# Six layers of windowed attention and feed-forward on one core: rotary tables once per layer, scores for the maxima by head pairs, the feed-forward two bodies behind, the output projection in halves

## The chip, the core and the metric

One NeuronCore of a Trainium2 chip runs the whole program. The metric is the device time of one execution in microseconds (us); where kernels are compared, it is the median of several executions. Engines: PE (TensorE), DVE (VectorE), ACT (ScalarE), POOL (GpSimd) and SP, whose queue only issues DMAs. They run side by side and are tied by semaphores; each takes its own instructions in order.

## The reference, cut

Four sequences of 512 tokens and 128 features pass a global attention block, and then six layers of local attention and a gated feed-forward:

```python
x = x + global_attention(layernorm(x))          # 16 heads of 8, causal, linear bias
for i in range(6):
    t = shift_tokens(x)                         # upper 64 features from the token before
    q, k, v = split(t @ Wqkv[i], 3)             # 16 heads of 64
    q = l2norm(q) * qs;  k = l2norm(k) * ks
    q = q * cos * scale + rotate_half(q) * sin * scale
    k = k * cos / scale + rotate_half(k) * sin / scale
    x = local_attention(q, k, v) @ Wo[i] + x    # windows of 32, each sees the one before
    xn = layernorm(shift_tokens(x)) * g + b
    a, gate = split(xn @ W1[i] + b1, 2)         # 128 -> 2 x 341
    x = (a * gelu(gate)) @ W2[i] + b2 + x
```

## The kernel before

**Setup, about 370 us.** Constants are loaded, and the global attention runs in 16 groups of four heads (`scores_by_query`, `scores_by_key`, `attend_global`). A dictionary `EXTRA` puts extra matmuls, whose result nobody reads (`extra`, L635), ahead of some projections: 33 in one burst in group 2, then one at a time.

**Layers.** A *body* is one sequence in one layer: 24 bodies, `g` from 0 to 23, all of them but the first and last in a hardware loop on PE. A body has four *groups* of four heads; `n = 4 * g + grp` counts them. Features lie on the partitions and 512 tokens along the free axis. The PSUM is eight banks of 128x512 float32; `ring[0]` is banks 0 and 1, and so on. Banks 0 to 3 hold scores (one head each) and then the attended values (0, 1) and the sums of probabilities (2); banks 4 to 7 hold the projection of q (4, 5) and k (6, 7), the norms, and every small result beside them.

The work is pipelined by hand. While group n is attended, group n+1 is projected:

- PE, per group: `max_scores(n)` (bf16 scores whose row maxima are wanted; L823 masks, L830 products), `project` q of n+1 (L599 to L601, three matmuls for each product, since weights and inputs are split into two parts), `turn_max(n)` (L839), `project` k, `turned_scores(n)` (L847, L854, L861), `norm2` (L803) of q, `attend` phase 0 (L890 sums, L903), `norm2` of k, `attend` phase 1 (L894 and L896 sums, L901) and phase 2 (L901, L903).
- DVE: `maxima` (L1417), `times_tables` for q and k (L1396: four products of 128x512 each with a rotary table, scaled by a per-feature factor in the same instruction), `final` q and k (L1407), `normalise_out` (L1426).
- ACT: `square` q (L1134), `max_row` (L1159), `square` k, `exps` (L1166), `rnorm` (L1140, L1143), `invert_sums` (L1173, L1175).
- POOL: `sum_squares` (L495), `rotate` (L499).

Between these lie the value tiles of the next half (`value_tile`), the output projection (`out_proj`, L912, eight matmuls into bank 7, four of them at the start of the next body) and the feed-forward of the body before (`f = g - 1`): `mid` (L1433), `shift_tokens`, `mean`, `centre`, `var` in group 0; `norm_ffn` (L1443 to L1448), `up` 0 to 2 and `gelus` in group 1; `up` 3 to 5 and `value` (L1456) in group 2; `down` (L941) and `residual` (L1464) in group 3. `shifted_input` on POOL (L504 to L516) prepares the next body's input in group 2. The order on each engine is the order of the code; waits by semaphore counts do the rest. `max_scores(n)` waits for both `final`s of n and for `normalise_out(n-1)`, because they share banks 0 and 1.

## Time and profile before

| | |
|---|---|
| median of 3 runs | 2258.26 us (2240.14 to 2293.06) |
| the profiled execution | 2272.05 us, of which the span is 2270.2 us |
| PE busy | 2037.3 us (90%) |
| DVE, ACT, POOL busy | 1482.4, 1164.2, 1113.8 us |
| mean granted TensorE clock | 0.952 of full speed |
| start of `mid` (L1433), first and last | 467.5 and 2237.4 us, 24 of them |

The profile is of one execution. The span runs from its first to its last instruction, and 1.9 us of the time lie around it. One body takes about 77.5 us.

### The profile page before, as it was taken

How to read it: one execution, taken by the hardware profiler on the slowest of the kernel's cores; microseconds unless marked ns; L12 is line 12 of the kernel's file. 1: busy time of each engine (PE TensorE's matmuls, PEld its weight loads, DVE VectorE, ACT ScalarE, POOL GpSimd, SP SyncE). 2: the span in 40 equal slices, each digit the busy share in tenths (PEclk: the TensorE clock that was granted, in tenths of full speed). 3: DMA queues.
4: the chain of work that ended last, by engine and by line, in shares of the span. 5: the costliest groups of instructions: out<-in, count | busy, mean ns of one | idle time of the engine just before them, and what ended most of it. 6: DMA issues, size and time to landing. Idle time of an engine off the chain costs nothing.

```text
span 2270.2 us, 97105 instructions
## 1 busy us (share of the span) xinstructions
PE 2037.3 (90%) x43820; PEld 1267.6 (56%) x43820; DVE 1482.4 (65%) x1808; ACT 1164.2 (51%) x1689; POOL 1113.8 (49%) x969
## 2 busy tenths in 40 slices
PE   2999997899999999999999999999999999999996
PEld 1444444565565566556555655565566555555663
DVE  4443543776676677667766866686677667766772
ACT  1443543564465455545545654565455545554661
POOL 5222312544484545675444845455655358544540
PEclk9985956999999999999999999999999999999998
DMA  4000000000010000010000100000000001000000
GB/s 134 5 1 1 2 2 1 3 3 3 3 30 13 13 3 3 11 31 13 3 3 3 30 12 13 3 3 17 26 13 3 3 3 30 12 7 3 3 3 20
DMA packets 43024, 27.94 MB, mean 12 GB/s; under 512 B 12036, under 2 KB 40834, under 8 KB 42498
## 3 DMA queue, kind: packets, MB, share of 16 engines
q1 hardware_dynamic: 42626, 21.55, 3.4%
q8 instruction: 382, 6.26, 1.1%
q14 instruction: 16, 0.13, 0.0%
HBM read 20.49 MB, written 1.05 MB: 9 GB/s over the span
## 4 chain that ended last, share of the span: by engine, by line
PE 55%; DVE 14%; issue 8%; POOL 1%; ACT 1%; DVEq 0%; ACTq 0%; POOLq 0%
PE ring L912 8%; PE ring L803 6%; PE ring L599 6%; PE ring L854 5%; PE ring L601 4%; PE ring L600 4%; PE ring L901 4%; PE ring L903 3%; PE ring L941 3%; DVE parts_sb L1446 2%; DVE o_feat L1426 2%; PE ring L830 2%; DVE by_cos L1396 2%; DVE by_sin L1396 2%; PE ring L823 2%
## 5 line engine op out<-in xcount | busy, mean ns | idle before, releaser
L495 POOL TENSOR_TENSOR sq_sum<-sq 128x512 f32<-128x512 f32 x192 | 245.1, 1278 | 760.1 <-ACT sq L1134 720.5
L499 POOL TENSOR_TENSOR by_cos<-by_cos,by_sin 128x1024 f32<-128x1024 f32 x192 | 460.9, 2422 | 0.0
L1134 ACT ACTIVATE sq<-ring 128x1024 f32<-128x1024 f32 x192 | 196.7, 1025 | 399.0 <-PE ring L601 399.0
L1407 DVE SCALAR_TENSOR_TENSOR fin<-r_norm,by_cos 128x1024 f32<-128x1024 f32 x192 | 328.4, 1723 | 48.5 <-ACT r_norm L1143 45.3
L1396 DVE SCALAR_TENSOR_TENSOR by_cos<-ring,scales,rot_sb 128x512 f32<-128x512 f32 x384 | 269.8, 745 | 90.6 <-ACT sq L1134 90.6
L1417 DVE TENSOR_REDUCE neg_max<-ring 128x8 bf16<-128x768 f32 x192 | 175.6, 960 | 217.5 <-PE ring L830 217.5
L599 PE MATMUL ring<-parts_sb,w_hi 128*128 128x512 f32 (+1 forms) x528 | 243.8, 462 | 38.4 <-DVE x_mid L1433 19.1
L1396 DVE SCALAR_TENSOR_TENSOR by_sin<-ring,scales,rot_sb 128x512 f32<-128x512 f32 x384 | 269.0, 743 | 0.0
L803 PE MATMUL ring<-sq_sum,wide_sb 128*128 128x512 f32 x384 | 217.3, 648 | 3.6 <-DVE by_sin L1396 3.1
L1166 ACT ACTIVATE probs_t<-ring 128x768 f32<-128x768 f32 x192 | 145.3, 809 | 137.4 <-PE ring L861 137.4
L601 PE MATMUL ring<-parts_sb,w_lo 128*128 128x512 f32 (+1 forms) x528 | 210.7, 399 | 0.0
L901 PE MATMUL ring<-probs_t,v_sb 64*32 64x96 f32 x6144 | 206.4, 248 | 4.5 <-issue 0.8
L600 PE MATMUL ring<-parts_sb,w_hi 128*128 128x512 f32 (+1 forms) x528 | 210.4, 398 | 0.0
L1321 DVE TENSOR_REDUCE row_max<-ring 128x2 f32<-128x256 f32 (+3 forms) x128 | 104.2, 824 | 149.7 <-PE ring L662 149.1
L1140 ACT ACTIVATE r_norm<-ring,wide_sb 128x512 f32<-128x512 f32 x192 | 132.4, 689 | 134.0 <-PE ring L803 134.0
L903 PE MATMUL ring<-probs_t,v_sb 64*32 64x96 f32 (+1 forms) x6144 | 191.8, 241 | 0.3
L854 PE MATMUL ring<-fin 32*64 32x96 f32 x12288 | 181.2, 252 | 10.3 <-issue 10.3
L854 PEld LDWEIGHTS ring<-fin 32*64 32x64 f32 x12288 | 172.1, 131 | 20.1 <-issue 15.8
L912 PE MATMUL ring<-o_feat,wo_sb 128*128 128x512 f32 x384 | 178.9, 598 | 4.0 <-issue 3.3
L901 PEld LDWEIGHTS ring<-probs_t,v_sb 64*32 64x32 f32 x6144 | 148.3, 105 | 54.9 <-issue 46.7
L903 PEld LDWEIGHTS ring<-probs_t,v_sb 64*32 64x32 f32 x6144 | 141.2, 106 | 18.7 <-issue 18.7
L1152 ACT ACTIVATE v_sb<-ring 128x512 f32<-128x512 f32 x192 | 111.3, 592 | 78.1 <-PE ring L601 71.0
(173 smaller groups left out, 3597.1 us busy)
## 6 DMA issues: line engine op xcount, KB each, us to landing
w_raw<-in_L_ffn_Wqkv SPq DMA_DIRECT2D x48, 192.0 KB, 2.8
wo_sb<-in_L_ffn_Wo SPq DMA_DIRECT2D x48, 64.0 KB, 2.0
w_raw<-in_L_ffn_W SPq DMA_DIRECT2D x6, 341.0 KB, 3.4
rot_sb<-in_rotary SPq DMA_DIRECT2D x1, 1024.0 KB
out<-x_tok SPq DMA_DIRECT2D x16, 64.0 KB, 1.6
by_cos<-in_masks SPq DMA_DIRECT2D x1, 896.0 KB
state<-in_blocks SPq DMA_DIRECT2D x1, 768.0 KB
w_sb<-in_L_ffn_W SPq DMA_DIRECT2D x6, 128.0 KB
```

Of the source, the lines that this page charges most:

```text
L495: pool.tensor_tensor(sq_sum[:, i, :], sq[:, i, 0, :], sq[:, i, 1, :], ALU.add).then_inc(s_ss[i], 1)
L499: pool.tensor_tensor(rotated[:, i, :, :], by_cos[:, i, :, :], by_sin[:, i, :, :], ALU.add).then_inc(s_rot[i], 1)
L599: pe.matmul(dst, lh, rh, start=True, stop=False)
L600: pe.matmul(dst, lh, rl, start=False, stop=False)
L601: return pe.matmul(dst, ll, rh, start=False, stop=True)
L803: pe.matmul(bank[4 + 2 * i], head_ones, sq_sum[:, i, :], start=True, stop=True).then_inc(s_n2[i], 1)
L854: pe.matmul(bank[r][half(e), c * REACH:(c + 1) * REACH], k_fin[head_rows(r), x, WINDOW + at:WINDOW + at + HALF_P], q_fin[head_rows(r), x, ...
L901: mm = pe.matmul(dst, w, p, start=(phase == 1 and i == 0), stop=True, skip_group_check=True)
L903: mm = pe.matmul(dst, w, p, start=(phase == 0 and i == 0), stop=True, skip_group_check=True)
L912: mm = pe.matmul(bank[7], wo_sb[:, a, :], o_feat[:, a, :], start=(a == 0), stop=(a == 2 * GPB - 1))
L1396: one = dve.scalar_tensor_tensor(out=dst, in0=bank[4 + 2 * i + x], scalar=scales[:, i, factor, bass.ds(l, 1)], in1=table, op0=ALU.mult, op ...
L1407: dve.scalar_tensor_tensor(out=dst, in0=r_norm[:, i, :].unsqueeze(1).to_broadcast([P, 2, TOK]), scalar=NORM_CAP, in1=rotated[:, i, :, :], ...
```

## The change

1. `layer_tables` (new, ACT): once per layer and for q and for k, the two rotary tables are multiplied with the per-feature factors into a new buffer `tabs`. `times_tables` then has two products of 128x1024 in place of four scaled ones of 128x512. `rotate` becomes two instructions of 128x512, crossed between the halves. ACT's loop is over layers of four bodies.
2. `max_scores` is called by head pairs: first heads 2 and 3 (banks 2 and 3), which wait for the Ln of the sums and no longer for `normalise_out`, then heads 0 and 1. In groups 0, 1 and 3 a value tile stands between. `maxima` follows in the same order. `max_row` moves from ACT to DVE, behind `maxima`.
3. The feed-forward is spread over two bodies: body g has `mid`, `mean`, `centre`, `var`, `norm_ffn` of `f = g - 1` (groups 0 to 3) and `up`, `gelus`, `value`, `down`, `residual` of `old = g - 2` (groups 0 to 2). Banks change accordingly.
4. `out_proj` is done in halves: parts 0 to 3 in group 3 of the body, added to the state by `first_half` (DVE, new), parts 4 to 7 in group 0 of the next body, added by `mid`. `x_mid` is no longer used in the layers; all lies in `state`.
5. The sums of probabilities are done tile by tile (16 matmuls of 96 columns for each half of the partitions in place of 4 of 384, and of 4 of 288 and 4 of 64), so that each of the three phases of `attend` has 16 matmuls on the upper and 16 on the lower half of the rows, four by four.
6. The burst in the setup has 75 extra matmuls in place of 33 (`EXTRA[(2, 0)]`). The epilogue has the rest of the last two feed-forwards.

The core of the diff:

```diff
             def rotate(n, i):
                 pool.wait_ge(s_tab[i], n + 1)
-                pool.tensor_tensor(rotated[:, i, :, :], by_cos[:, i, :, :], by_sin[:, i, :, :], ALU.add
+                pool.tensor_tensor(rotated[:, i, 0, :], by_cos[:, i, 0, :], by_sin[:, i, 1, :], ALU.add)
+                pool.tensor_tensor(rotated[:, i, 1, :], by_cos[:, i, 1, :], by_sin[:, i, 0, :], ALU.add
                                    ).then_inc(s_rot[i], 1)
...
                             pool.wait_ge(s_rot[1], n + 2)
                     if grp == 2 and not last:
-
                         pool.wait_ge(s_p[1], GPB * (g + 1))
                         pool.wait_ge(s_v, V_HALF * (2 * g + 2))
-                        shifted_input(g + 1, 1 if first else g)
+                        shifted_input(g + 1, 1 if age < 2 else g - 1)
...
+            def max_scores(n, pair):
+                if pair == 1:
+                    pe.wait_ge(s_fin[0], n + 1)
+                    pe.wait_ge(s_fin[1], n + 1)
+                    if not (isinstance(n, int) and n == 0):
+                        pe.wait_ge(s_lns, n)
+                elif not (isinstance(n, int) and n == 0):
                     pe.wait_ge(s_nrm, n)
+                heads = range(2 * pair, 2 * pair + 2)
                 for b in range(2):
                     for e in range(2):
-                        for r in range(GROUP):
+                        for r in heads:
                             pe.matmul(bank[r][half(e), 0:NEAR], eye_half[head_rows(r), b, :],
                                       (near_first, near_mask)[e][head_rows(r), b, :], start=(b == 0), stop=False)
                 for c in range(CHUNKS):
                     for x in range(2):
                         for e in range(2):
-                            for r in range(GROUP):
+                            for r in heads:
                                 at = HALF_P * (2 * c + e)
                                 mm = pe.matmul(bank[r][half(e), c * REACH:(c + 1) * REACH],
                                                upper_half(q_fin[head_rows(r), x, at:at + HALF_P]),
...
-            def attend_half(grp, x, e, r):
+            def attend_part(grp, x, e, dst, fresh):
                 for i in range(CHUNKS):
-                    at = HALF_P * (2 * i + e)
+                    tile = 2 * i + e
+                    at = HALF_P * tile
                     q = min(REACH, TOK - at)
-                    first = (GROUP * grp + r) * DIM_HEAD + x * HALF_HEAD
-                    yield (bank[x][head_rows(r), at:at + q], v_sb[half(e), i, first:first + HALF_HEAD],
-                           probs_t[half(e), r, i * REACH:i * REACH + q])
-
...
-                    for dst, w, p in even[i] if even else ():
-                        mm = pe.matmul(dst, w, p, start=(phase == 1 and i == 0), stop=True, skip_group_check=True)
-                    for dst, w, p in odd[i] if odd else ():
-                        mm = pe.matmul(dst, w, p, start=(phase == 0 and i == 0), stop=True, skip_group_check=True)
+                even, odd = ((2, 0), (1, 2), (0, 1))[phase]
+                fresh = ((True, True), (True, False), (False, False))[phase]
+                steps = list(zip(attend_part(grp, even, 0, bank[even], fresh[0]), attend_part(grp, odd, 1, bank[odd], fresh[1])))
+                for at in range(0, len(steps), GROUP):
+                    for side in range(2):
+                        for step in steps[at:at + GROUP]:
+                            dst, w, p, start = step[side]
+                            mm = pe.matmul(dst, w, p, start=start, stop=True, skip_group_check=True)
                 mm.then_inc((s_half, s_sums, s_o)[phase], 1)
 
-            def out_proj(f, parts):
...
+            def body(g, age=2, last=False):
+                f, old = g - 1, g - 2
                 for grp in range(GPB):
                     n = GPB * g + grp
                     nxt = not (last and grp == GPB - 1)
                     gn, grp_n = (g, grp + 1) if grp + 1 < GPB else (g + 1, 0)
-                    max_scores(n)
+                    if grp == 2 and age > 1:
+                        pe.wait_ge(f_he, NF * g - NF - 1)
+                    max_scores(n, 1)
+                    if grp == 0:
+                        pe.wait_ge(s_ln[1], n + 1)
+                        pe.wait_ge(s_ve, V_HALF * (2 * g + 1))
+                        value_tile(g, 1, 0, 6)
+                    if grp == 1:
+                        if age > 0:
+                            pe.wait_ge(f_mid, g)
+                        value_tile(g, 1, 2, 7)
+                    if grp == 3 and nxt:
+                        pe.wait_ge(s_ln[1], n + 1)
+                        pe.wait_ge(s_xs, g + 2)
+                        value_tile(g + 1, 0, 0, 6)
+                    max_scores(n, 0)
                     if nxt:
-                        q_bank_free(n + 1, g, grp, first)
+                        q_bank_free(n + 1, g, grp, age)
                         project(n + 1, gn, grp_n, 0)
-                    if ffn and grp == 0:
-                        out_proj(f, range(4, 8))
                     turn_max(n)
                     if nxt:
-                        k_bank_free(n + 1, g, grp, first)
+                        k_bank_free(n + 1, g, grp, age)
                         project(n + 1, gn, grp_n, 1)
                     turned_scores(n)
                     if nxt:
+                        pe.wait_ge(s_tab[0], n + 2)
+                    if grp == 0 and age > 1:
+                        up(old, 0)
+                    if grp == 1 and age > 0:
+                        mean(f)
+                    if grp == 2 and age > 1:
+                        up(old, 5)
+                    if grp == 3 and nxt:
+                        value_tile(g + 1, 0, 1, 5)
+                    if nxt:
                         norm2(n + 1, 0)
-                    if ffn and grp == 0:
-                        mean(f)
+                    attend(n, g, grp, 0)
+                    if grp == 0:
+                        pe.wait_ge(s_ln[0], n + 2)
+                        value_tile(g, 1, 1, 4)
                     if grp == 1:
-                        value_tile(g, 1, 2, 5)
-                    if ffn and grp == 2:
-                        up(f, 3)
-                    if ffn and grp == 3:
-                        down(f)
-                    attend(n, g, grp, 0)
+                        pe.wait_ge(s_ln[0], n + 2)
+                        value_tile(g, 1, 3, 4)
+                    if grp == 2 and age > 0:
+                        pe.wait_ge(s_ln[0], n + 2)
+                        var(f)
+                    if grp == 3 and nxt:
+                        pe.wait_ge(s_ln[0], n + 2)
+                        value_tile(g + 1, 0, 2, 4)
                     if nxt:
                         norm2(n + 1, 1)
+                    if grp == 0 and age > 0:
+                        out_proj(f, 1, 0)
+                    if grp == 1 and age > 1:
+                        up(old, 3)
+                    if grp == 3:
+                        if last:
+                            pe.wait_ge(f_x, g)
+                        out_proj(g, 0, 0)
                     attend(n, g, grp, 1)
-                    if grp == 1:
-                        value_tile(g, 1, 3, 7)
-                    if ffn and grp == 2:
-                        up(f, 4)
+                    if grp == 0 and age > 0:
+                        out_proj(f, 1, 1)
+                    if grp == 1 and age > 1:
+                        up(old, 4)
+                    if grp == 2 and age > 1:
+                        down(old, (0, 1))
                     if grp == 3:
-                        out_proj(g, range(0, 2))
+                        out_proj(g, 0, 1)
                     attend(n, g, grp, 2)
-                    if grp == 0:
-                        if ffn:
-                            var(f)
-                        pe.wait_ge(s_ln[0], n + 2)
-                        value_tile(g, 1, 0, 4)
-                        value_tile(g, 1, 1, 7)
-                    if grp == 1 and ffn:
-                        pe.wait_ge(s_ve, V_HALF * (2 * g + 2) - 1)
-                        up(f, 0)
-                        pe.wait_ge(s_ve, V_HALF * (2 * g + 2))
-                        up(f, 1)
-                        pe.wait_ge(s_ln[0], n + 2)
-                        up(f, 2)
-                    if grp == 2 and ffn:
-                        pe.wait_ge(s_ln[0], n + 2)
-                        up(f, 5)
+                    if grp == 2 and age > 1:
...
+            def layer_tables(l, i):
+                if not (isinstance(l, int) and l == 0):
+                    act.wait_ge(s_tab[i], GPB * SEQS * l)
+                for part, x, factor in ((0, 0, 0), (0, 1, 1), (1, 0, 0), (1, 1, 2)):
+                    one = act.activation(tabs[:, i, part, x, :], rot_sb[:, 2 * i + part, :], ACT.Identity,
+                                         scale=scales[:, i, factor, bass.ds(l, 1)])
+                one.then_inc(s_lt[i], 1)
+
...
             def times_tables(n, l, i):
                 dve.wait_ge(s_sq[i], n + 1)
+                if l is not None:
+                    dve.wait_ge(s_lt[i], l + 1)
                 if not (isinstance(n, int) and n == 0):
                     dve.wait_ge(s_rot[i], n)
                     dve.wait_ge(s_fin[i], n)
-                cos, sin = rot_sb[:, 2 * i, :], rot_sb[:, 2 * i + 1, :]
-                for dst, x, factor, table in ((by_cos[:, i, 0, :], 0, 0, cos), (by_cos[:, i, 1, :], 1, 1, cos),
-                                              (by_sin[:, i, 0, :], 1, 2, sin), (by_sin[:, i, 1, :], 0, 0, sin)):
-                    one = dve.scalar_tensor_tensor(out=dst, in0=bank[4 + 2 * i + x],
-                                                   scalar=scales[:, i, factor, bass.ds(l, 1)], in1=table,
-                                                   op0=ALU.mult, op1=ALU.mult)
-                one.then_inc(s_tab[i], 1)
+                dve.tensor_tensor(by_cos[:, i, :, :], ring[2 + i][:], tabs[:, i, 0, :, :], ALU.mult)
+                dve.tensor_tensor(by_sin[:, i, :, :], ring[2 + i][:], tabs[:, i, 1, :, :], ALU.mult).then_inc(s_tab[i], 1)
 
...
-            def normalise_out(n, g, grp):
+            def max_row(n):
+                dve.wait_ge(s_tm, n + 1)
+                if not (isinstance(n, int) and n == 0):
+                    dve.wait_ge(s_st, n)
+                dve.tensor_copy(neg_row[:, 0:TOK], bank[3]).then_inc(s_nm, 1)
+
+            def normalise_out(n, grp):
                 dve.wait_ge(s_sum, n + 1)
                 dve.wait_ge(s_o, n + 1)
-                if grp == 0 and g is not None:
-                    dve.wait_ge(f_wo, g)
                 dve.tensor_tensor(o_feat[:, 2 * grp:2 * grp + 2, :], ring[0][:],
                                   inv_sums[:].unsqueeze(1).to_broadcast([P, 2, TOK]), ALU.mult).then_inc(s_nrm, 1)
 
+            def first_half(g):
+                at = (g % SEQS) * TOK
+                dve.wait_ge(f_wa, g + 1)
+                dve.tensor_tensor(state[:, bass.ds(at, TOK)], bank[7], state[:, bass.ds(at, TOK)], ALU.add
+                                  ).then_inc(f_part, 1)
+
             def mid(f):
-                dve.wait_ge(f_wo, f + 1)
-                dve.wait_ge(f_x, f + 1)
                 at = (f % SEQS) * TOK
-                dve.tensor_tensor(x_mid[:], bank[7], state[:, bass.ds(at, TOK)], ALU.add).then_inc(f_mid, 1)
+                dve.wait_ge(f_wb, f + 1)
+                dve.wait_ge(f_part, f + 1)
+                dve.tensor_tensor(state[:, bass.ds(at, TOK)], bank[7], state[:, bass.ds(at, TOK)], ALU.add
+                                  ).then_inc(f_mid, 1)
 
             def centre(f):
...
                     maxima(n)
-                    if ffn and grp == 0:
-                        mid(f)
+                    max_row(n)
                     if nxt:
                         times_tables(n + 1, l, 0)
                         times_tables(n + 1, l, 1)
-                    if ffn and grp == 0:
+                    if grp == 1 and age > 0:
                         centre(f)
-                    if ffn and grp == 1:
-                        norm_ffn(f)
-                    if ffn and grp == 3:
-                        residual(f)
-                    if ffn and grp == 2:
-                        value(f, 0)
+                    if grp == 2 and age > 1:
+                        value(old, 2)
                     if nxt:
                         final(n + 1, 0)
-                    if ffn and grp == 2:
-                        value(f, 1)
+                    if grp == 1 and age > 1:
+                        value(old, 0)
+                    if grp == 3 and age > 0:
+                        norm_ffn(f)
                     if nxt:
                         final(n + 1, 1)
-                    normalise_out(n, None if first else g, grp)
-                    if ffn and grp == 2:
-                        value(f, 2)
+                    if grp == 0 and age > 0:
+                        mid(f)
+                    if grp == 1 and age > 1:
+                        value(old, 1)
+                    if grp == 3:
```

## Rows read from the trace of the kernel before

**Rows 1.** Page before: TensorE clock granted in 40 slices of the span, in tenths

```profile
PEclk9985956999999999999999999999999999999998
```

**Rows 2.** Windows of one body, its four groups: length, each engine's busy us, PEclk

```profile
1313.10:1334.30 21.20, 19.38 (x430) 12.03 (x438) 13.27 (x15) 9.88 (x15) 8.51 (x7) 1.00 0.10 28
1334.30:1351.20 16.90, 15.91 (x419) 10.76 (x415) 14.60 (x16) 11.99 (x18) 7.68 (x4) 1.00 0.01 3
1351.20:1367.80 16.60, 14.57 (x413) 9.88 (x413) 14.05 (x16) 10.17 (x14) 11.43 (x9) 1.00 0.02 4
1367.80:1390.80 23.00, 21.96 (x489) 13.79 (x489) 13.68 (x15) 10.26 (x15) 12.22 (x8) 1.00 0.10 28
```

**Rows 3.** Timeline of PE, same body: start, us, operation, [idle before <-releaser]

```profile
1313.14 0.53 PE L823 MATMUL ring<-mask_sb 32*64 32x384 bf16 x16 [0.93 <-issue]
...
1320.88 0.47 PE L599 MATMUL ring<-parts_sb,w_hi 128*128 128x512 f32 x1 [0.84 <-DVE x_mid L1433]
...
1324.57 0.62 PE L854 MATMUL ring<-fin 32*64 32x96 f32 x34 [0.44 <-issue]
...
1351.22 0.53 PE L823 MATMUL ring<-mask_sb 32*64 32x384 bf16 x16 [0.68 <-DVE o_feat L1426]
...
1354.23 0.40 PE L839 MATMUL ring<-mask_sb,neg_max 128*128 128x128 bf16 x4 [0.24 <-DVE neg_max L1417]
...
1367.84 0.53 PE L823 MATMUL ring<-mask_sb 32*64 32x384 bf16 x16 [1.65 <-DVE o_feat L1426]
```

**Rows 4.** Timeline of PE, group 2: products for the maxima, then the projection of q

```profile
1351.54 0.76 PE L830 MATMUL ring<-fin 32*64 32x96 bf16 x64
1352.36 0.47 PE L599 MATMUL ring<-parts_sb,w_hi 128*128 128x512 f32 x1
1352.67 0.40 PE L600 MATMUL ring<-parts_sb,w_hi 128*128 128x512 f32 x1
1352.91 0.39 PE L601 MATMUL ring<-parts_sb,w_lo 128*128 128x512 f32 x1
```

**Rows 5.** Timeline of PE, groups 2 and 3: the attention's phases and the down-projection

```profile
1364.39 0.29 PE L901 MATMUL ring<-probs_t,v_sb 64*32 64x96 f32 x4
...
1365.27 0.46 PE L599 MATMUL ring<-parts_sb,w_hi 128*85 128x512 f32 x1
...
1375.81 2.74 PE L941 MATMUL ring<-gates,w_sb 128*128 128x512 f32 x6
1378.48 0.53 PE L890 MATMUL ring<-probs_t,ones 64*32 64x384 f32 x4
...
1379.60 1.13 PE L803 MATMUL ring<-sq_sum,wide_sb 128*128 128x512 f32 x2
1380.66 0.45 PE L894 MATMUL ring<-probs_t,ones 64*32 64x288 f32 x4
...
1381.84 1.98 PE L912 MATMUL ring<-o_feat,wo_sb 128*128 128x512 f32 x4
```

**Rows 6.** Grouped instructions: line, operation, count | busy us, mean ns | idle before

```profile
L1396 DVE SCALAR_TENSOR_TENSOR by_cos<-ring,scales,rot_sb 128x512 f32<-128x512 f32 x384 | 269.8, 745 | 90.6 <-ACT sq L1134 90.6
...
L1426 DVE TENSOR_TENSOR o_feat<-ring,inv_sums 128x1024 f32<-128x1024 f32 x96 | 117.0, 1219 | 29.5 <-PE ring L903 28.7 <-ACT inv_sums L1175 0.8
...
L1179 ACT ACTIVATE sq_f<-x_cen 128x512 f32<-128x512 f32 x24 | 14.7, 613 | 11.1 <-DVE x_cen L1437 11.1
```

**Rows 7.** Timelines of POOL and DVE in groups 2 and 3

```profile
1358.45 4.69 POOL L499 TENSOR_TENSOR by_cos<-by_cos,by_sin 128x1024 f32<-128x1024 f32 x2
...
1361.21 3.02 DVE L1407 SCALAR_TENSOR_TENSOR fin<-r_norm,by_cos 128x1024 f32<-128x1024 f32 x1
...
1367.88 1.08 POOL L514 TENSOR_TENSOR parts_sb<-state,parts_sb 64x511 fp32r<-64x511 f32 x1
```

**Rows 8.** Instructions of line 1433: ns min/median/max, first and last start

```profile
L1433 DVE TENSOR_TENSOR x_mid<-ring,state x24: 691/692/692, 467.5 to 2237.4; 128x512 f32<-128x512 f32 x24
```

**Rows 9.** Timeline of PE in the setup: the burst of extra matmuls

```profile
59.54 9.19 PE L635 MATMUL ring<-mask_sb 128*128 128x512 bf16 x33
```

300 lines of the change are left out of this document (170 added, 130 removed).

## The prediction, made before the changed kernel was run

> **What bounds the kernel now.** I read the page first. PE is busy in 90% of the span, and the granted clock is 9 tenths or more in every slice behind the setup, while it falls to 5 and 6 within it [rows 1]. So there are two parts: a setup in which the clock decides, and 24 bodies in which PE does. The windows of one body, the one whose `mid` starts at 1320.0 us, say how near to its limit PE is there: its four groups take 21.2, 16.9, 16.6 and 23.0 us, 77.7 in all, with PE busy for 71.8 of them at the full clock and DVE for 55.6 [rows 2]. The two long groups carry the output projection, the value tiles and the down-projection; the middle ones are short of PE work.
>
> The 5.9 us in which PE is idle have names in the timeline [rows 3]: 0.93 us at the loop's end, 0.84 for `mid` (the projection of k needs bank 7), 0.44 inside L854 and 0.34 ahead of the output projection with nothing waited for (one row is shown), 0.68 and 1.65 ahead of `max_scores` in groups 2 and 3 (for `normalise_out`), and 0.24 ahead of `turn_max` for the maxima, a wait that stands in groups 1 and 3 as well at 0.19 and 0.16 (one row again). That is 5.5 us, in nine stalls. Each also has a tail of some 0.16 us in front of it that counts as busy: a matmul of 512 columns is shown as 0.40 us, and the next begins 0.24 after it [rows 4]. What a change can win is this idle time, and busy time of PE, nothing else, as long as DVE's chain stays below a group.
>
> **The change part by part, for one body.**
>
> *Sums tile by tile.* Phase 0 takes 1.12 us (1378.48 to 1379.60) and phase 1 takes 1.18 (1380.66 to 1381.84). Phase 2, which already has 16 and 16 matmuls of 96 columns on the two halves of the rows, takes 0.88 (1364.39 to 1365.27) [rows 5]. Afterwards all three have its form: 0.24 + 0.30 = 0.54 us less for each group, **-2.2 us** for a body, all of it on PE and so on the path.
>
> *Scores by head pairs.* Now 16 mask matmuls take 0.32 us (1351.22 to 1351.54), the 64 products and the change back to the projection 0.82 [rows 3, 4]: 1.14 us. By pairs, half as many 32x64 tiles of the array work at a time. The masks are two rounds of 384 columns: 384/2.4 GHz = 0.16 us each, which fits the 0.32, so each half needs 0.32 again: +0.32. For the products, the trace shows one width only. If it is the instruction that costs, each half takes half as long, and the price stays +0.32. If it is the round of one weight load and one product in each tile, each half takes as long as the whole: +1.14. The nearest rows speak for the upper end more than for the lower: phase 0 has half of its tiles busy with short products and isn't faster than phase 2 but slower [rows 5]. But the sums in the other half disturb it. I take 0.8, a little above the middle: 3.2 us for a body, **+3.2**, bounds +1.3 and +4.6. Below nothing is excluded, since the masks alone cost 0.32.
>
> *What this buys.* The first half needs banks 2 and 3 only, and with the value tile behind it it covers `normalise_out`, 1.22 us [rows 6]. The second half's products end later, but the reduction is then only one pair behind, under the six matmuls of 0.24 us of projection q: the three waits of 0.2 us go. The 0.84 for `mid` goes, since that step now falls at the end of group 0 and its reader comes a group later. The waits at the loop's end, at the output projection and in L854 stay.
>
> *Where PE waits next.* DVE's `final` q doesn't get through while POOL rotates k: it began at 1361.21, took 3.02 us, and ended at 1364.23, 1.1 after the rotation's end at 1363.14, which is 11.9 us after the group's start [rows 3, 7]. The scores of the maxima are now 0.8 us longer, and the value tile in groups 0, 1 and 3 adds 0.8 (three matmuls and their lead): the rotation ends at 12.7 or 13.5 us, `final` q at 13.8 or 14.6, `final` k 1.2 later. Groups 0 and 3 have 19 us of PE work and more [rows 2], so it is in time there. In group 1 DVE has `value` 0 ahead of `final` k and `value` 1 behind it, 0.7 each, and group 2's scores need the bank of the latter: 14.6 + 0.7 + 1.2 + 0.7 = 17.2 us, against PE's 15.9 + 0.3 = 16.2 to 16.4. About 0.8 us late, and 0.3 more for `normalise_out` ahead of the second pair. In group 3 the first value tile needs the shifted input, which POOL has ready 5.8 us after the rotation (1368.96 against 1363.14 [rows 7]): at 12.7 + 5.8 = 18.5 us from the start of group 2. That group has 14.6 us of PE work now, 0.3 more from above, and var and down for two `up`, 2.0 more: PE is there at 16.9 + 0.7 = 17.6, and waits 0.9, with the semaphore 1.0. So idle time is 0.93 + 0.34 + 0.44 + 1.1 + 1.0 = 3.8 where it was 5.5 (-1.7), and four stalls fewer are worth 0.16 each in tails: **-2.3 us** for a body, bounds -3.3 (these late steps hidden) and 0 (rival D).
>
> *DVE, ACT, POOL.* Eight scaled products of 0.745 us, 6.0 for a group, become four like L1426, 1.22 us each, 4.9; both read PSUM and one table. The copy of the maxima, nearest to L1433's 0.69 us, goes into the gap in which DVE waited for ACT's square, 90.6 us over the run [rows 6, 8]. Both are off the path, as DVE is busy for only 55.6 of 77.7 us; I cost them at nothing. If `final` k became the bound in every group, they would be worth 1.1 us for a group one way and 0.7 the other. What is queued behind the new wait of `max_row` are the tables, and they wait for ACT's square of the same moment anyway. The tables of the next layer are eight activations of 0.61 us [rows 6], 4.9 us of ACT at the end of group 2; ACT's next need is the square 3 to 4 us into group 3, so nothing, or up to 1 us in six places. POOL's rotation in two instructions costs 0.1 us and may let DVE's `final` in between: nothing taken. SP's loads of Wo and W2 wait for the same counts, W2's one body later, with a body to spare.
>
> Sum for a body: -2.2 + 3.2 - 2.3 = **-1.3 us**, and 22 bodies have it all: -29 us.
>
> *The ends.* Bodies 0 and 1 lose 6 `up` and one `down` (2.7 us [rows 5], the `up` 0.7 to 0.9 each): -7. The epilogue takes them in beside a chain that is mostly waiting, with one more pair of table loads on ACT: +3. The first tables come while PE waits for POOL's first input: +1, bounds 0 and 5.
>
> *The burst.* 33 extra matmuls took 9.19 us [rows 9], from 59.54, and at full clock one takes 512/2.4 GHz = 0.213. The added 42 come when the clock is up: **+9 us** on PE, which is what the setup waits for. What the clock does for the rest of the setup is another matter: in this execution it fell there several times, and I see no row that ties the falls to the burst. I count nothing, and 25 us each way in the range; that is also how far the three runs lie apart.
>
> Total: -29 - 7 + 3 + 1 + 9 = **-23 us** against the profiled execution's own 2272, 2249. That execution lies 14 us above the median of the runs shown, and I carry the difference over to it: **2235 us**, 1.0% faster. Within 2% (2213 to 2303) a measurement of this kernel hardly tells a change from none.
>
> **The rivals.** *A, the forecast*, 2213 to 2275 on its own: 0.48.
>
> *B, cheap pairs and a covered tail.* The products cost by the instruction, the pairs +1.3 us, and the shifted input and `value` 1 come in time (idle and tails -3.3): -2.2 + 1.3 - 3.3 = -4.2 us, 22 times is -92, with the ends +6: 2172. For it: DVE and POOL have free time in every group [rows 2]. Against it: phase 0 [rows 5]. 0.25.
>
> *C, slower: each pair takes as long as all four heads.* +4.6 us for a body, and a scores stage longer by 1.1 us pushes projection q, the tables, the rotation and with them `final` and the shifted input back, so that only `mid`'s wait and one other go (-1.0): -2.2 + 4.6 - 1.0 = +1.4, and 0.8 for the later shifted input: +2.2, 22 times is +48, with +6: 2312. It decides from about 1.1 us for each group, where the pairs eat both gains. For it: the round in one tile, weight load and product, is the same whatever the others do. Against it: 64 products in 0.82 us are already near the pace at which instructions come. 0.12. The Trainium skill, TensorEngine Tiling (Array Packing), section Theoretical Speedup, gives up to 4x for a small dimension of at most 32, in proportion to the tiles that work side by side; by that rule half the tiles give half the pace, which is this rival. No row of before has the half-filled form to hold against it.
>
> *D, the cover doesn't cover.* The first pair can't start before `final` k, and if that is what ends last in each group (DVE's order puts `value`, `norm_ffn` and `centre` ahead of it), releasing the banks early gains nothing: idle time as before, -2.2 + 3.2 = +1.0, 22 times is +22, with +6: 2286. For it: the wait of 1.65 us in group 3 followed a `final` that came late. Against it: in groups 0 and 3 PE has 4 us more work than this chain is long. 0.15.
>
> **How the numbers follow.** Range: from just below B to D and a bad clock, 2160 to 2295, which leaves out half of C and the lower edge of B. Faster by over 2%: B with most of its spread, and the lower edge of A: 0.31. Slower by over 2%: most of C and the upper edge of D: 0.13. Within: 0.56.
>
> **What would show it.** All three phases of `attend` at 0.88 us. L830 in two lots: 0.3 us each for B, 0.55 for C. L823's waits of 0.68 and 1.65 us gone as such, with about 1.1 left in group 2. No wait of L599 for `mid`. A first value tile in group 3 that waits for POOL by about 1 us. In the setup, 75 extra matmuls in some 18 us. The body, from `mid` to `mid`, at 76.2 us. I am wrong if the body differs from that by more than 3 us, or if the granted clock of the setup moves the time by more than all of this.

## The result, and the profile after

Slower. The changed kernel takes 2337.36 us (median of 10 executions, 2310.56 to 2362.57) against 2257.15 (10, 2233.37 to 2298.86): ratio 1.0332, 95% interval 1.0273 to 1.0391. The forecast was 2235, and 2295 was the end of its range. Some executions of one kernel are slower than others at a lower granted clock; the medians in this text are of all executions, the ratios and intervals only of those within 1.5% of the kernel's fastest, and where a single one is left (e3 and e10 below) no ratio is given. The profiled execution took 2332.66 us, 61 more than the one of before (2272). Where these 61 us arise can be read from `mid`: the first starts at 468.0 us and the last at 2298.2, in the kernel before at 467.5 and 2237.4 [rows 8]. The stretch between them is 60.3 us longer, so setup and epilogue add nothing; the loss is in the bodies.

The page of after. The line of the granted clock is to be held against [rows 1]: before it was 9 throughout behind the setup, now an 8 stands in it in eight slices between the tenth and the last.

```profile
PE 2123.1 (91%) x47702; PEld 1331.3 (57%) x47702; DVE 1446.1 (62%) x1544; ACT 1166.2 (50%) x1641; POOL 1192.3 (51%) x1161
PEclk9987688999999989999999899899889989988998
```

PE is as busy as before, 91%; what changed is how fast it ran while it was. Windows of one body, first group 1, 2 and 3, then group 0 of the next body, as in [rows 2]; behind them four stretches cut out of groups 3 and 0 (length, then each engine's busy us, the granted clock, share and rate of the DMA):

```profile
1268.50:1284.60 16.10, 15.82 (x446) 10.59 (x442) 12.33 (x13) 11.01 (x15) 12.57 (x15) 1.00 0.07 18
1284.60:1300.80 16.20, 15.91 (x451) 9.88 (x440) 12.23 (x12) 10.34 (x15) 14.24 (x19) 1.00 0.10 28
1300.80:1327.10 26.30, 21.87 (x469) 14.01 (x469) 16.04 (x16) 13.04 (x20) 22.29 (x32) 0.87 0.11 31
1327.10:1349.50 22.40, 22.40 (x471) 14.46 (x475) 12.13 (x11) 11.35 (x15) 9.79 (x9) 0.85 0.04 11
...
1303.30:1310.20 6.90, 6.86 (x55) 4.71 (x56) 1.41 (x2) 2.25 (x4) 4.75 (x12) 0.51 0.16 44
1320.40:1327.10 6.70, 3.95 (x101) 2.07 (x84) 4.33 (x5) 1.82 (x3) 6.13 (x12) 1.00 0.01 4
1327.10:1334.00 6.90, 6.90 (x89) 4.74 (x89) 1.93 (x2) 0.60 (x1) 0.00 (x0) 0.51 0.02 6
1334.00:1349.50 15.50, 15.50 (x383) 9.72 (x386) 10.20 (x9) 10.75 (x14) 9.79 (x9) 1.00 0.04 13
```

The middle groups run at the full clock and are 0.8 and 0.4 us shorter than in [rows 2]. Groups 3 and 0 hold a stretch of 6.9 us each in which the clock is at the lower of its two levels, 1.2 GHz (0.51 in the row), although PE is busy throughout. Each costs half its length, 3.4 us. What PE did before each is in its timeline (start, us, operation, [idle before <-releaser]):

```profile
1303.35 0.79 PE L608 MATMUL ring<-w_hi,parts_sb 128*128 128x512 f32 x1 [1.68 <-POOL parts_sb L519]
1303.93 0.63 PE L609 MATMUL ring<-w_lo,parts_sb 128*128 128x512 f32 x1
...
1320.57 1.98 PE L928 MATMUL ring<-o_feat,wo_sb 128*128 128x512 f32 x4
1322.49 0.94 PE L920 MATMUL ring<-probs_t,v_sb 64*32 64x96 f32 x64
1323.36 0.50 PE L608 MATMUL ring<-w_hi,parts_sb 128*128 128x512 f32 x1
1323.70 0.39 PE L609 MATMUL ring<-w_lo,parts_sb 128*128 128x512 f32 x1
1323.93 0.40 PE L610 MATMUL ring<-w_hi,parts_sb 128*128 128x512 f32 x1
1327.08 0.73 PE L848 MATMUL ring<-mask_sb 32*64 32x384 bf16 x8 [2.75 <-issue]
```

Two pauses: 1.68 us for the shifted input at the first value tile of group 3, and 2.75 us at the end of PE's loop. The same matmul of 512 columns takes 0.39 us ahead of a pause and 0.63 behind it. At the loop's end no other engine was waited for. DVE's last step for the scores had ended at 1323.11, as its timeline shows (ACT's Ln of the sums, at 1321.33):

```profile
1321.70 1.41 DVE L1476 SCALAR_TENSOR_TENSOR fin<-r_norm,by_cos 128x1024 f32<-128x1024 f32 x1
1323.04 0.68 DVE L1505 TENSOR_TENSOR state<-ring,state 128x512 f32 x1
```

So it is PE's own way back to the loop's first instruction. What it consists of stands in the profile's DMA rows. In the window 1324.30:1325.35, just behind the last matmul of the old turn, one packet of the queue for instructions is on its way, 5.6% of 16 engines' time in 1.05 us, which is 0.94 us:

```profile
q8 instruction: 1, 0.02, 5.6%
```

It holds 16 KB and lands at 1325.33; the next matmul starts 1.75 us later. All 20 pauses of 2.66 us and more at the loop's end have such a packet, 0.05 to 0.12 us after PE runs dry, and end 1.65 to 1.79 us after it has landed. (The queue isn't marked as PE's; that it is follows from these times.) So the way back is the loading of the loop's first instructions, about 1.0 us, and some 1.7 us more; what is still queued on PE when the load starts is taken off the pause. Before, the pause was 0.93 us [rows 3]: the load ran from 1310.27 to 1311.54, with twelve value matmuls and four f32 matmuls of 1.88 us at the loop's end to cover it; now three value matmuls and the 64 short ones of phase 2 stand there, and the load starts when they are done. Waits of PE from 420 to 2200 us (us in total, times, longest):

```profile
PE ring L848 <- issue: 57.3, 22, 3.2
PE ring L608 <- POOL parts_sb L519: 28.6, 20, 1.7
```

Of these pauses (those over 0.9 us, from 470 to 2150 us: 20 at the loop's end and 19 for the shifted input) 38 of 39 have a stretch at the lower clock behind them. A body with both falls takes about 81.9 us from `mid` to `mid`, most of the later ones do; the mean over all 23 steps is 79.6 us, 77.0 in the kernel before.

### The profile page after: what moved, and what is told of

Read it like the earlier page. It is cut to its first block and busy times, and to the rows that moved or that the text cites. A ratio compares the mean times of both kernels' runs of the same rounds, so it can differ in the third digit from the quotient of the medians.

```text
span 2330.9 us, 104695 instructions
## 1 busy us (share of the span) xinstructions
PE 2123.1 (91%) x47702; PEld 1331.3 (57%) x47702; DVE 1446.1 (62%) x1544; ACT 1166.2 (50%) x1641; POOL 1192.3 (51%) x1161
## 3 DMA queue, kind: packets, MB, share of 16 engines
HBM read 20.49 MB, written 1.05 MB: 9 GB/s over the span
## 5 line engine op out<-in xcount | busy, mean ns | idle before, releaser
L1476 DVE SCALAR_TENSOR_TENSOR fin<-r_norm,by_cos 128x1024 f32<-128x1024 f32 x192 | 289.5, 1508 | 201.5 <-ACT r_norm L1206 164.4
L504 POOL TENSOR_TENSOR by_cos<-by_cos,by_sin 128x512 f32<-128x512 f32 x192 | 329.0, 1714 | 0.0
L920 PEld LDWEIGHTS ring<-probs_t,v_sb 64*32 64x32 f32 x12288 | 209.3, 105 | 128.5 <-issue 128.2
L608 PE MATMUL ring<-parts_sb,w_hi 128*128 128x512 f32 (+1 forms) x528 | 274.3, 519 | 8.5 <-POOL parts_sb L519 5.5
L920 PE MATMUL ring<-probs_t,v_sb 64*32 64x96 f32 (+1 forms) x12288 | 270.3, 245 | 1.6 <-PE ring L920 1.0
L1467 DVE TENSOR_TENSOR by_cos<-ring,tabs 128x1024 f32<-128x1024 f32 x192 | 234.3, 1220 | 22.9 <-ACT sq L1197 13.1
L503 POOL TENSOR_TENSOR by_cos<-by_cos,by_sin 128x512 f32<-128x512 f32 x192 | 246.3, 1283 | 0.0
L1468 DVE TENSOR_TENSOR by_sin<-ring,tabs 128x1024 f32<-128x1024 f32 x192 | 233.3, 1215 | 0.0
L609 PE MATMUL ring<-parts_sb,w_hi 128*128 128x512 f32 (+1 forms) x528 | 232.1, 440 | 0.0
L920 PE MATMUL ring<-probs_t,ones 64*32 64x96 f32 (+1 forms) x6144 | 179.5, 246 | 4.7 <-issue 2.4
L848 PE MATMUL ring<-mask_sb 32*64 32x384 bf16 x1536 | 113.6, 374 | 73.8 <-issue 57.9
L920 PEld LDWEIGHTS ring<-probs_t,ones 64*32 64x32 f32 x6144 | 133.8, 106 | 78.3 <-issue 77.9
L879 PE MATMUL ring<-fin 32*64 32x96 f32 x12288 | 172.9, 252 | 1.3 <-issue 1.3
```

What stands on the lines that cost most here:

```text
L503: pool.tensor_tensor(rotated[:, i, 0, :], by_cos[:, i, 0, :], by_sin[:, i, 1, :], ALU.add)
L504: pool.tensor_tensor(rotated[:, i, 1, :], by_cos[:, i, 1, :], by_sin[:, i, 0, :], ALU.add).then_inc(s_rot[i], 1)
L608: pe.matmul(dst, lh, rh, start=True, stop=False)
L609: pe.matmul(dst, lh, rl, start=False, stop=False)
L920: mm = pe.matmul(dst, w, p, start=start, stop=True, skip_group_check=True)
L1467: dve.tensor_tensor(by_cos[:, i, :, :], ring[2 + i][:], tabs[:, i, 0, :, :], ALU.mult)
```

## The experiments

All are compared with the kernel before on the same chip; its medians were 2260.43, 2258.37 and 2271.54 us in the three groups of four. "Clock" is the granted clock from 470 to 2150 us, in which all are in their bodies (1.00 in the kernel before, 0.93 in the changed one).

| run | median us | lowest to highest | ratio, 95% interval | clock |
|---|---|---|---|---|
| e1 after, loop written out | 2194.95 | 2173.56 to 2207.43 | 0.9699 [0.961, 0.9789] | 0.98 |
| e2 before, loop written out | 2234.57 | 2225.57 to 2308.36 | 0.9893 [0.9825, 0.9962] | 0.99 |
| e3 after, pauses filled | 2303.59 | 2267.3 to 2306.37 | not given | 0.98 |
| e4 after, whole scores | 2315.86 | 2307.47 to 2323.82 | 1.0266 [1.0205, 1.0328] | 0.94 |
| e5 after, work at the end | 2240.83 | 2239.8 to 2247.14 | 0.9898 [0.9829, 0.9966] | 0.96 |
| e6 written out and filled | 2176.52 | 2170.93 to 2193.93 | 0.9631 [0.9555, 0.9708] | 0.99 |
| e7 before, short end | 2365.89 | 2351.02 to 2377.15 | 1.0447 [1.0357, 1.0537] | 0.97 |
| e8 after, burst 33 | 2396.14 | 2387.15 to 2418.22 | 1.0587 [1.049, 1.0685] | 0.92 |
| e9 burst 33 and pad 42 | 2353.66 | 2332.97 to 2366.01 | 1.0404 [1.0265, 1.0544] | 0.93 |
| e10 burst 43 | 2398.62 | 2356.55 to 2411.15 | not given | 0.93 |
| e11 written out, burst 33 | 2192.19 | 2189.51 to 2210.07 | 0.972 [0.9604, 0.9836] | 0.98 |
| e12 written out, again | 2173.34 | 2170.57 to 2185.22 | 0.9634 [0.953, 0.9738] | 0.99 |

**The loop taken away (e1, e2).**

```diff
-            with pe.Fori(2, BODIES - 1) as g:
+            for g in range(2, BODIES - 1):
                 body(g)
```

> The changed kernel with PE's hardware loop over bodies 2 to 22 written out, nothing else. Theory T1: the 2.75 us in which PE stands still at each loop end are the way back of the loop, shown because only short work stands ahead of it now, and each such pause, and the 1.7 us wait for the shifted input, is followed by a fall of the clock for some 6.8 us, which costs 3.4 us of PE work. Then the pause at the loop end is gone, with one of the two falls per body: 2.5 + 3.4 = about 6 us for each of 21 bodies, 120 us less: 2337 - 120 = 2215. Theory T2 (the clock falls because the scores by pairs fill only half of the array): the pause goes, both falls stay: 21 x 2.5 = 50 us less, 2285. Theory T3 (the pause is a wait for another engine's work): no change, 2337.

e2 is the same edit on the kernel before.

> The kernel before with PE's hardware loop written out: the control. Its pause at the loop end is 0.93 us and its clock does not fall in the bodies. T1: 22 x 0.8 = 18 us less than before, 2240, and no more. T2 the same. T3: no change.

Without PE's loop the changed kernel is 142 us faster than with it, and faster than the kernel before. The kernel before gains 23 us from the same edit. Its waits in the bodies, 460 to 2150 us:

```profile
PE ring L608 <- issue: 21.6, 17, 1.6
...
PE ring L608 <- POOL w_lo L492: 5.0, 5, 1.7
PE ring L848 <- issue: 4.8, 7, 0.8
```

L848's 56 us in this window are down to 5, and the clock is back at 0.98. The 21.6 and 5.0 us together are still the wait for the shifted input: in the one of 1.58 us that ends at 1252.18, POOL's last part of it ran from 1250.99 to 1252.07. This wait and the falls that often follow it are what is left, with some 12 us of pauses inside the turned scores (L879, L886), each of which also ends 1.3 to 1.6 us after a packet of instructions has landed. 142 us is 20 more than expected: some 51 us of pauses are gone, and the clock goes from 0.93 to 0.98 over 1680 us, 84 us, where one fall for each body, 71, had been counted; the falls behind the shifted input became fewer and shorter too.

**The pauses filled (e3).** Idle matmuls where PE waits, on banks that are free there.

```diff
                     if grp == 3 and nxt:
                         pe.wait_ge(s_ln[1], n + 1)
+                        for _ in range(8):
+                            pe.matmul(bank[6], eye16, mask_sb[:, 0:TOK], start=True, stop=True)
                         pe.wait_ge(s_xs, g + 2)
...
                         value_tile(g + 1, 0, 3, 6)
+                        pe.wait_ge(s_ve, V_HALF * (2 * g + 2) + 2)
+                        for _ in range(12):
+                            pe.matmul(bank[5], eye16, mask_sb[:, 0:TOK], start=True, stop=True)
```

> The changed kernel with matmuls whose result nobody reads: 8 ahead of the wait for the shifted input (1.7 us at full clock) and 12 behind the last value tile of a body (2.6 us). T1: they lie in time in which PE stood still, so they cost little, and the clock stays up in both places: 2 x 3.4 = 7 us less for each body, and the way back of the loop hidden: 2337 - 21 x 7 = 2190, between 2180 and 2230. T2: the clock falls as before, 2320 to 2350. T3: the matmuls come on top where the wait is for another engine only in part: 2337 to 2390.

The clock came back as expected, 0.98, the time didn't: 2303.59 (one of the four executions took 2267.30), and in the trace the mean from `mid` to `mid` is 77.9 us where 79.6 had been. PE's timeline at the loop's end says why:

```profile
1313.74 2.54 PE L1051 MATMUL ring<-mask_sb 128*128 128x512 bf16 x11
1317.14 0.52 PE L848 MATMUL ring<-mask_sb 32*64 32x384 bf16 x8 [0.87 <-issue]
...
1319.19 0.20 PE L855 MATMUL ring<-fin 32*64 32x96 bf16 x1
1320.26 0.54 PE L855 MATMUL ring<-fin 32*64 32x96 bf16 x31 [0.88 <-issue]
```

The fillers took 2.54 us and saved 1.9 of the 2.75; then PE ran dry a second time, after nine matmuls of the loop, for 0.88 us. In all 4.3 us where 2.75 had been. (The profile has records of 11 of the 12 fillers.) Ahead of the shifted input they fit into the wait, which falls from 28.6 us in total to 0.4. The fillers do lie beside the load of instructions, which here starts some 2.4 us before PE runs dry; but it takes 1.6 us in the mean where it took 1.0 in the changed kernel, and the second pause follows another load, of 1.2 us. So the way back isn't a wait of fixed length that idle work covers one for one. My sum for this run had taken it as that.

**The rival of the half-filled array (e4).** The scores of all four heads at once again, behind the value tile, everything else as changed.

```diff
-                    max_scores(n, 1)
                     if grp == 0:
...
-                    max_scores(n, 0)
+                    max_scores(n)
```

> The changed kernel with the scores for the maxima done for all four heads at once again, behind the value tile, as soon as the values are normalised. T2: the clock stays up, 7 us less for each body by it, 2 us less by the faster scores, 1 to 2 us more for the wait on the normalised values: about 2190. T1: the pauses stay (the one at the loop end is now 2.75 us and more, since the first scores come later), so the falls stay: -2 + 1.5 for each body, 2325 to 2345.

2315.86 us, 9 below the range of T1, with the clock at 0.94: the falls stay, so the half-filled array isn't their cause. The waits stay too (the way back is put down to L608 here, since the value tile is the loop's first work); 460 to 2150 us:

```profile
PE ring L608 <- issue: 52.9, 18, 3.3
PE ring L608 <- POOL parts_sb L519: 46.6, 20, 2.5
```

**Long work at the loop's end (e5).** The loop is kept; the last four f32 matmuls of the output projection move behind phase 2 and the value tile, DVE's `first_half` behind `normalise_out`.

```diff
-                    if grp == 3:
-                        out_proj(g, 0, 1)
                     attend(n, g, grp, 2)
...
                         value_tile(g + 1, 0, 3, 6)
+                    if grp == 3:
+                        out_proj(g, 0, 1)
```

> The changed kernel with PE's loop kept, but with long work at its end: the second projection half of the attention's output (four f32 matmuls, 1.98 us) moves behind phase 2 of attend and the last value tile, and DVE's first_half moves behind normalise_out. Theory 1 (the way back of PE's hardware loop is hidden by what is queued ahead of it, and a pause of 2 us and more is followed by about 6.8 us at half clock): the wait of 2.75 us at the loop's end falls to about 1, as before the change, and the half clock behind it goes, 1.7 + 3.4 = 5 us for a body, 22 times is 110: 2227 us, low stretches in the bodies from 282 us to about 150. Theory 2 (the clock falls with the mean activity of a body, whatever its order): the same low time, 2300 to 2337 us.

2240.83 us, 14 above the expectation and 97 below the changed kernel, with not one instruction more or less. In PE's timeline the loop's end is a pause of 1.50 us with no fall behind it (L848 at 0.52 us); in the same body the shifted input's pause of 1.66 has one (L848 at 0.85):

```profile
1327.50 0.49 PE L608 MATMUL ring<-w_hi,parts_sb 128*128 128x512 f32 x1 [1.66 <-POOL parts_sb L519]
...
1328.38 0.85 PE L848 MATMUL ring<-mask_sb 32*64 32x384 bf16 x8
...
1350.08 0.52 PE L848 MATMUL ring<-mask_sb 32*64 32x384 bf16 x8 [1.50 <-issue]
```

Other bodies differ: of the 22 pauses at the loop's end, 0.72 to 1.53 us, seven have a stretch of half clock that begins 1.2 to 2.2 us behind them. The load of instructions starts some 1.1 to 1.7 us before PE runs dry now.

**Loop written out and the other pause filled (e6).** e1's edit and the first hunk of e3.

> The changed kernel with PE's loop written out, and eight idle matmuls ahead of the wait for the shifted input in group 3: both pauses are treated. Theory 1 (pauses bring the clock down): low stretches in the bodies fall from 91 us to 30 or less, worth (91 - 30) / 2 = 30 us against the 2195 us of the written-out form alone: 2165 us, the fastest so far. Theory 2 (what is left there has another cause): 2185 to 2200.

2176.52 us, clock 0.99. Against e1 that is 18 less, but e12, which is e1's kernel again, took 2173.34: the filler's own gain isn't shown. These two are the fastest versions, 3.7% faster than the kernel before.

**The reverse (e7).** The kernel before; its four value tiles and the output projection behind them move from behind phase 2 to ahead of it, with nothing added or left out.

```diff
                         out_proj(g, range(0, 2))
+                    if grp == 3 and nxt:
+                        pe.wait_ge(s_ln[0], n + 2)
+                        value_tile(g + 1, 0, 0, 4)
...
+                    if grp == 3:
+                        out_proj(g, range(2, 4))
                     attend(n, g, grp, 2)
```

> The reverse, on the kernel before: the long work at the end of PE's loop (twelve value matmuls of the next body and the second part of the output projection) moves ahead of phase 2 of attend, so that only short matmuls stand at the loop's end; nothing is added or left out. Theory 1: the wait at the loop's end grows from 0.93 to 2.7 us or more (normalise_out, 1.2 us, lies beside it), a stretch of some 6.8 us at half clock follows in most bodies, 1.8 + 3.4 = 5 us for a body: 2257 + 22 x 5 = 2370 us. Theory 2 (the fall is a property of the changed kernel's half-filled array or its denser work): only the wait, +1.8 x 22 = 40, 2297 us, with the clock at full in the bodies.

2365.89 us, 4 from the expectation (2370). The loop's end in PE's timeline, and the window behind it:

```profile
1342.09 1.88 PE L912 MATMUL ring<-o_feat,wo_sb 128*128 128x512 f32 x4
...
1348.41 0.70 PE L823 MATMUL ring<-mask_sb 32*64 32x384 bf16 x16 [3.57 <-issue]
```
```profile
1348.40:1352.00 3.60, 3.59 (x85) 2.96 (x86) 1.83 (x2) 0.00 (x0) 0.00 (x0) 0.53 0.02 5
```

So the order alone, in a kernel that has none of the change's other parts, makes the pause (0.93 to 3.57 us) and the fall. The wait for the normalised values isn't it: `normalise_out` ended at 1346.22, 2.19 us before the first scores; the load of instructions lasted from 1345.63 to 1346.80, 1.61 before them. It started 0.79 us after PE had run dry, where the changed kernel's starts at once, and that makes this pause the longer one; what holds it up isn't shown. All 20 pauses of 3.4 to 3.9 us there have a fall. This one lasts about 3.6 us; eight are of this kind, the other twelve last 6.8 us and begin 0.6 to 2.0 us before the pause's end. `mid` to `mid` is 81 to 82 us in nearly every body.

**The burst (e8 to e12).** `EXTRA[(2, 0)]` from 75 back to 33, alone (e8), with the 42 others as idle matmuls ahead of PE's loop (e9), to 43 (e10), and to 33 with the loop written out (e11), beside e1's kernel (e12).

> The changed kernel with the burst of the setup back from 75 to 33 extra matmuls. If the burst costs what its matmuls take, 9 us less: 2328 us. If it is what keeps the setup's clock up (low stretches there were 130 us against 174 before), they grow by 40 us and the time by 20 - 9: 2348 us. If the falls in the bodies hang on the setup's clock, which I don't expect, more than 30 us either way.

2396.14 us, 59 above the changed kernel, and a new thing in the trace: PE runs dry twice at each start of the loop, the second time after seven matmuls:

```profile
1374.49 0.51 PE L848 MATMUL ring<-mask_sb 32*64 32x384 bf16 x7 [2.71 <-issue]
1377.76 0.47 PE L848 MATMUL ring<-mask_sb 32*64 32x384 bf16 x1 [2.75 <-issue]
```

The second pause is a load of instructions as well. The window 1374.80:1377.70 has one packet of 16 KB, which lands 1.35 us before the next matmul:

```profile
q8 instruction: 1, 0.02, 3.2%
```

> The changed kernel with 33 extra matmuls in the setup's burst and the 42 others, as idle matmuls, right ahead of PE's loop, so that the loop's instructions stand in the program where they stand with a burst of 75. With 33 alone the trace showed a second pause in every body, 2.75 us after the first seven matmuls of the loop. Theory 1 (where the loop begins in the program decides where its instructions run out): the second pause is gone, the bodies take 81.9 us as in the changed kernel, 9 us for the idle matmuls: 2335 to 2350 us. Theory 2 (the short burst leaves the clock or the state of the setup worse, and that lasts): both pauses and bodies of 82 to 85 us stay, 2396 to 2405 us.

With the pad the second pause is gone (L848 <- issue, 460 to 2150 us; the changed kernel has 55.8 us in 21 there), at 2353.66 us, 4 above the expectation's upper end:

```profile
PE ring L848 <- issue: 54.4, 20, 3.1
```

> The changed kernel with a burst of 43, ten matmuls more than the run before it. Theory 1: the second pause moves by ten matmuls, from behind seven of the loop's first to behind some seventeen, which is among the products of the first pair, and stays at 2.5 us or more: 2390 to 2400 us. Theory 2 (the burst's length by itself): no second pause moves, and the time lies between 2396 and 2337, near 2382.

The time is as expected, 2398.62 (though one of the four executions took 2356.55), the place isn't: L848 pauses once, and new pauses stand at two later lines.

```profile
PE ring L848 <- issue: 55.8, 20, 3.2
...
PE ring L886 <- issue: 25.9, 20, 1.5
PE ring L610 <- issue: 14.8, 19, 1.5
```

The number of instructions ahead of the loop thus decides where in the body PE runs dry again (the new pauses, too, end 1.3 to 1.6 us after a packet of 16 KB has landed), but not by one place for each matmul.

> PE's loop written out, burst of 33. With the loop gone only the setup is left of the burst's effect. The forecast counted 9 us for the added 42. If that is all: 9 us below the written-out form with 75 of the same call, 2186 us. If the longer burst keeps the setup's clock up (low stretches 130 us against 198 in the two looped forms), 34 - 9 = 25 us above it: 2220 us.

> The changed kernel with PE's loop written out, burst of 75, once more, as the partner of the run with 33 on the same chip: 2195 us as in the first call, 2185 to 2205.

2192.19 against 2173.34 us, in ranges that don't overlap: on this chip the shorter burst is 19 us slower without the loop. The windows of the first 390 us of e11 and of e12 show a part of it (the clock is the third number from the right):

```profile
0.00:390.00 390.00, 308.36 (x4091) 168.08 (x4119) 184.59 (x350) 171.46 (x283) 125.31 (x138) 0.85 0.08 21
```
```profile
0.00:390.00 390.00, 303.90 (x4411) 168.95 (x4441) 190.85 (x356) 176.03 (x291) 131.00 (x141) 0.92 0.08 22
```

Over all profiled executions, the seven kernels with 33 or 43 have 0.77, 0.87, 0.80, 0.74, 0.77, 0.74 and 0.85 there, mean 0.79; the seven with 75 have 0.83, 0.82, 0.82, 0.93, 0.92, 0.92 and 0.92, mean 0.88. The two sets overlap, and e1 and e12, one kernel on two chips, have 0.82 and 0.92. Nor is all of the difference in the setup: the first `mid` starts at 454.9 us in e11 and at 445.6 in e12, and the other 13 us lie in the bodies, where e1 differs from e12 by 12 us as well. e1's executions (2173.56 to 2207.43 us) overlap those of e11. So a longer burst probably keeps the setup's clock higher; how much time that is worth isn't shown.

## Why the prediction was wrong

The time failed by 102 us, and the sign with it. The step that failed is that "The waits at the loop's end, at the output projection and in L854 stay": the one at the loop's end was kept at 0.93 us and measured 2.75, and what a pause does to the clock in the bodies was put at nothing, where two falls cost 6.8 us of a body. Point by point, for a body:

*Sums tile by tile*: right. Phase 2 takes 0.87 us (1322.49 to 1323.36); 0.88 was forecast.

*Scores by head pairs*: too dear. At the full clock, PE's timeline in group 1:

```profile
1267.72 0.52 PE L848 MATMUL ring<-mask_sb 32*64 32x384 bf16 x8
1268.07 0.52 PE L855 MATMUL ring<-fin 32*64 32x96 bf16 x32
1268.52 0.49 PE L608 MATMUL ring<-w_hi,parts_sb 128*128 128x512 f32 x1
```

0.35 for the masks and 0.45 for the products, and 0.85 in the second half: 1.65 us where 1.14 had been, +0.5 for a group against +0.8 forecast. The masks cost a whole round again; 32 products take half of what 64 did, so for them the instruction costs and not the round. The Trainium skill (TensorEngine Tiling (Array Packing), Theoretical Speedup) gives up to 4x for a small dimension of at most 32, which rival C read as a pace in proportion to the tiles at work. Read so, it fits the masks (0.35 us for half of them against 0.32 for all) and not these products (0.45 us for half against 0.82). The body is 1.2 us better than forecast by this.

*Late steps of group 2*: forecast 0.8 + 0.3, measured 0.28 and 0.29, 0.5 better. *No wait for `mid`*: right.

```profile
1284.12 0.52 PE L848 MATMUL ring<-mask_sb 32*64 32x384 bf16 x8 [0.28 <-DVE gates L1536]
...
1285.28 0.52 PE L848 MATMUL ring<-mask_sb 32*64 32x384 bf16 x8 [0.29 <-DVE o_feat L1499]
```

*Waits that stay*: wrong. The waits at the output projection and in L854 are all but gone, 0.7 better. The one at the loop's end grew from 0.93 to 2.75 us, +1.8: I had moved the long work away from it in my sum without asking what had hidden the way back. *The shifted input*: found, and 1.68 us instead of 1.0.

*The clock*: wrong, and this made the sign. I read it as a matter of the setup, since it stood at 9 and more in all bodies of before, and left a pause's price at its length. Each of the two pauses was followed by 6.9 us at half clock, which costs 6.8 us for both.

The sum: 76.2 + 1.8 + 0.7 + 6.8 - 1.2 - 0.5 - 0.7 = 83.1 us against 81.9 measured; 1.2 us is unaccounted for. Over 1780 us (420 to 2200) a clock of 0.93 instead of 1.00 is 125 us of full-speed work. With the loop written out in both kernels, the mean from `mid` to `mid` over all 23 steps is 74.1 us in e1 (changed) and 76.3 in e2 (before), so without the loop the edits are worth 2.2 us for a body, against the 1.3 of the sum.

*The burst*: probably the wrong sign. I counted +9 us and "no row that ties the falls to the burst". The 42 added matmuls take 8.0 us (17.20 for 75), but the setup's clock is 0.09 higher with 75 in the mean, and the first `mid` of the changed kernel starts no later than before (468.0 against 467.5 us). In the looped kernel going back to 33 costs 59 us; in the profiled executions 17 lie ahead of the first `mid` and 53 in the bodies, which have the second pause.

*The rivals*: C (2312) came nearest in size, but its reason, pairs that take as long as all four heads, holds for the masks only; none had this mechanism. What I missed is that all four priced pauses in PE and none priced what comes after them.

What the experiments show and what they don't. Shown: the loop's end decides (e1, e5), both ways (e7), and the half-filled array doesn't (e4). That the falls follow the pauses is shown by e3, where filling them brought the clock back while the time at the loop's end didn't shrink. That the way back is a load of instructions is read from the times of the packets, in every long pause at the loop's end; no run changed the load itself. Open: what a pause needs besides its length to bring the clock down. The kernel before has twelve pauses of 1.59 to 1.67 us ahead of the scores from 470 to 2150 us, as that of 1.65 in [rows 3], and one of them has a fall behind it; in the changed kernel nearly every pause of this length has. Open too are why a fall lasts 3.4 or 6.8 us, what makes up the 1.7 us between the load and the first matmul, and the step by which the second pause moves with the program.

## What to carry to other kernels

Ask of every pause that a change makes on TensorE not only how long it is but what the clock does after it: here two pauses in a body, of 1.7 and 2.8 us, cost 3.4 us each more than their length, while the kernel before bore one of 1.65 at the full clock. Keep long matmuls at the end of a hardware loop on PE, so that they cover the load of its first instructions, or write the loop out: on the kernel before that alone gave 1.1%, on the changed one it turned 3.3% slower into 3 to 4% faster. And when a part far from the loop is changed, look in the trace whether the loop's own pauses have moved before the difference is put down to that part.

## What the runs showed that was not expected

- The way back of PE's loop is 0.93, 1.50, 2.75 or 3.57 us, by what is queued ahead of it. The load of instructions in it takes about 1.0 us, and the first matmul comes some 1.7 us later. Twelve idle matmuls there shortened it by only 1.9 us for 2.5 spent, and PE ran dry again for 0.88.
- 42 instructions fewer in the setup put a second pause of 2.0 to 2.8 us into nearly every body of the loop, and 42 idle ones right ahead of the loop took it out.
- The half clock begins at the end of the pause (in the changed kernel from 0.5 us before it to 2.3 behind it), with PE busy for all of it in the body shown: 1327.10 to 1334.00 us at 0.51, and 1.00 from there on.
- POOL's rotation in two instructions lets DVE's `final` through sooner: beside it `final` q takes 1.76 us where it took 3.02 [rows 7], and POOL pays, with 2.25 us for the second half against 1.27 for the first. POOL's timeline, then DVE's:

```profile
1294.29 1.27 POOL L503 TENSOR_TENSOR by_cos<-by_cos,by_sin 128x512 f32<-128x512 f32 x1
1295.52 2.25 POOL L504 TENSOR_TENSOR by_cos<-by_cos,by_sin 128x512 f32<-128x512 f32 x1
```
```profile
1294.88 1.76 DVE L1476 SCALAR_TENSOR_TENSOR fin<-r_norm,by_cos 128x1024 f32<-128x1024 f32 x1 [0.78 <-ACT r_norm L1206]
```
